# A graph-attention layer: each 2 MB adjacency block requested as four column quarters

**Profiler page.** The page is one execution under the profiler, slowest core; times in us unless marked ns, Lnnn a source line. Parts: engine busy times, 40 slices in busy tenths (PEclk is TensorE's granted clock), DMA queues, the critical chain, the costliest instruction groups (busy, mean ns, idle before and its releaser), DMA issues.

```text
span 445.9 us, 5279 instructions
## 1 busy us (share of the span) xinstructions
PE 308.8 (69%) x1700; PEld 215.7 (48%) x1700; DVE 280.6 (63%) x593; ACT 236.8 (53%) x287; POOL 254.0 (57%) x283
## 2 busy tenths in 40 slices
PE   0869465565766787944996388897781887868880
PEld 0646233153543745821674155666561254747660
DVE  4844223596586857953771686999963899785110
ACT  1567176737445588474965676960373006241640
POOL 7111657777777776773077775775577727750001
PEclk9989759659889698996899599999796598998997
DMA  8989899989888887899968997952582114640000
GB/s 240 341 288 331 294 413 373 355 322 335 321 275 294 329 321 287 266 364 391 336 235 306 389 368 267 344 160 75 211 289 76 46 35 126 87 126 2 24 24 12
DMA packets 43838, 107.87 MB, mean 242 GB/s; under 512 B 10969, under 2 KB 33679, under 8 KB 39456
## 3 DMA queue, kind: packets, MB, share of 16 engines
q1 hardware_dynamic: 27552, 82.52, 50.2%
q0 software_dynamic: 11712, 24.77, 18.3%
q10 hardware_dynamic: 4544, 0.21, 0.7%
HBM read 109.47 MB, written 8.52 MB: 265 GB/s over the span
## 4 chain that ended last, share of the span: by engine, by line
DVE 22%; issue 19%; PE 18%; DMA 17%; POOL 15%; ACT 7%; POOLq 1%; SPq 0%; DVEq 0%; ACTq 0%
POOL slots L541 12%; DMA adj_sb<-in_adj 11%; PE ps L1428 3%; ACT mask L638 3%; DVE pv L1091 3%; DVE sc L1036 3%; DVE prod L1029 3%; PE ps L1337 3%; PE ps L1378 3%; DMA slots<-kv_table,idx 3%; POOL adj_sb L541 3%; PE ps L1316 2%; DMA kv_table<-slots 1%; DVE xn L858 1%; PE ps L1422 1%
## 5 line engine op out<-in xcount | busy, mean ns | idle before, releaser
L541 POOL DMA_INDIRECT slots<-kv_table,idx x208 | 207.8, 999 | 100.2 <-issue 64.5
L638 ACT ACTIVATE mask<-adj_sb 128x4096 bf16<-128x4096 int32 x32 | 115.5, 3611 | 36.5 <-DMA adj_sb<-in_adj 36.5
L1337 PE MATMUL ps<-mask,ident_w 128*128 128x512 bf16 x256 | 71.3, 429 | 51.2 <-ACT mask L638 30.6
L1378 PE MATMUL ps<-ident,pv 128*128 128x128 f32 x628 | 81.8, 294 | 20.4 <-DVE pv L1091 20.4
L1378 PEld LDWEIGHTS ps<-ident,pv 128*128 128x128 f32 x628 | 79.9, 210 | 26.8 <-issue 21.8
L1029 DVE TENSOR_TENSOR prod<-slots,ps 128x2304 f32<-128x2304 f32 x16 | 40.9, 2554 | 54.2 <-DMA slots<-kv_table,idx 53.3
L1337 PEld LDWEIGHTS ps<-mask,ident_w 128*128 128x128 bf16 x256 | 25.8, 106 | 84.7 <-issue 38.1
L1036 DVE TENSOR_REDUCE sc<-prod 128x144 f32<-128x2304 f32 (+2 forms) x18 | 44.6, 2478 | 0.2
L1091 DVE TENSOR_TENSOR pv<-slots,ps 128x1152 f32<-128x1152 f32 x32 | 41.9, 1350 | 0.5
L1414 PE MATMUL ps<-xnT,w_sb 128*128 128x512 f32 (+1 forms) x72 | 34.9, 633 | 1.8 <-ACT xnT L631 1.8
L1428 PEld LDWEIGHTS ps<-w_sb,gT 128*128 128x128 f32 x272 | 33.6, 198 | 3.9 <-issue 3.8
(11 more groups left out here) (175 smaller groups left out, 426.8 us busy)
## 6 DMA issues: line engine op xcount, KB each, us to landing
adj_sb<-in_adj SPq DMA_DIRECT2D x32, 2048.0 KB, 10.0
slots<-kv_table SPq DMA_DIRECT2D x16, 256.0 KB, 6.1
slots<-kv_table,idx POOLq DMA_INDIRECT x208
kv_table<-slots SPq DMA_DIRECT2D x3, 1024.0 KB, 9.7
xs<-in_x SPq DMA_DIRECT2D x4, 512.0 KB, 7.2
out_rows<-res SPq DMA_DIRECT2D x8, 256.0 KB, 3.9
q_table<-qs SPq DMA_DIRECT2D x1, 2048.0 KB, 16.1
kv_table<-slots SPq DMA_DIRECT2D x2, 512.0 KB, 6.7
```

The lines of the kernel that those rows point to most:

```text
L541: pool.indirect_dma_start(out=dst, out_offset=None, in_=table, in_offset=bass.IndirectOffsetOnAxis(ap=row.bitcast(U32), axis=0), bounds_ch ...
L638: act.activation(mask[:, j, :], adj_sb[:, j, :], ACT.Square, accum_out=degree[:, b:b + 1]).then_inc(s_mask, 1)
L1337: pe.matmul(bank, ident_w[:, q, :], mask[:, b % 2, QW * q + SEG * i:QW * q + SEG * (i + 1)], start=(q == 0), stop=False)
L1378: last = pe.matmul(ps[:, ATT, P * i:P * (i + 1)], pv[:, u % 2, n * i + s, :], ident[:, :], start=(s == 0), stop=(s == n - 1))
```

**Timings so far.**

| | before |
|---|---|
| time, median of 3 | 445.85 us |
| profiled execution: time / span | 447.65 us / 445.9 us |
| granted TensorE clock, mean | 0.875 |
| busy: PE / DVE / POOL / ACT | 308.8 / 280.6 / 254.0 / 236.8 us |
| HBM read / written | 109.47 / 8.52 MB |
| chain of waits: share of DVE / issue / PE / DMA / POOL / ACT | 22 / 19 / 18 / 17 / 15 / 7% |
| chain: the adjacency transfers' share | 11% |

**Computes.**

```python
qkv = layer_norm(x, g1, be1) @ w_qkv
q, k, v = (qkv[:, 0], qkv[:, 1], qkv[:, 2])          # after reshape(n, 3, HEADS, HEAD_DIM)
scores = jnp.einsum('nhd,mhd->hnm', q, k) * SCALE
mask = (adj != 0)[None, :, :]
scores = jnp.where(mask, scores, -jnp.inf)
attn = jax.nn.softmax(scores, axis=-1)
out = jnp.einsum('hnm,mhd->nhd', attn, v).reshape(n, DIM)
x = x + out @ w_proj + b_proj
h2 = layer_norm(x, g2, be2)
ff = jax.nn.gelu(h2 @ w1 + b1) @ w2 + b2
return x + ff
```

**Modification.** Each of the 32 loads in `load_adj` becomes four loads of 1,024 columns each, with the same semaphore; the wait in `make_mask` asks for four times the count. The mask is still made of the whole block at once.

```diff
+ADJ_PARTS = 4
...
             def load_adj(b):
                 wait_past(sp, s_mask, b - 1)
-                sp.dma_start(adj_sb[:, b % 2, :], adj_rows[b, :, :]).then_inc(s_adj[b % 2], 16)
+                for part in range(ADJ_PARTS):
+                    cols = slice(N // ADJ_PARTS * part, N // ADJ_PARTS * (part + 1))
+                    sp.dma_start(adj_sb[:, b % 2, cols], adj_rows[b, :, cols]).then_inc(s_adj[b % 2], 16)
...
-                act.wait_ge(s_adj[j], 16 * (b // 2) + 16)
+                act.wait_ge(s_adj[j], 16 * ADJ_PARTS * (b // 2 + 1))
```

**Effect.** The kernel now needs 2.1% more time.

The kernel takes 455.18 us (median of 4 runs, 454.0 to 455.52) against 445.69 us before (4 runs): a ratio of 1.0206, 95% interval 1.0180 to 1.0232, so 9.5 us slower. The profiled execution's span grows from 445.9 to 453.8 us, 7.9 us.

The account below looks back on a forecast made before the run. The prediction saw the kernel alternate between exposed adjacency transfers and gathers with arithmetic. Waits (5 us) and requests (1 to 2 us), less gathers (3 to 4 us), made about 3 us slower; it predicted 448 us, 80% between 438 and 459.

Parts of the forecast that it names:

- The sum of the terms: Whole kernel: 5 us over exposed waits plus 1 to 2 us for requests, less 3 to 4 us from gathers: about 3 us slower.
- The cost of more packets: Adjacency queue: about 13,800 more packets at an estimated 16 ns each cost 14 us on each engine, 0.45 us per block.
- the rate of the best slice: Adjacency packets on the DMA engines: assumed 413 GB/s over 16 engines, so their 67.1 MB take 2,600 engine-us.
- The exposed waits: ScalarE's masks: 12 of 32 end idle time on the block's transfer, 36.5 us together; added packets cost 5 us over them.
- The requests: Three further requests per block, 0.33 us each, delay the last quarter 1 us only where the queue would run dry; 1 to 2 us added.
- The gain from gathers: Gathers on the chain: smaller packets let their rows in sooner, giving 3 to 4 us back.

**Why the prediction was right and where it was wrong.**

The cause of the 9.5 us is that a block's last bytes arrive later after its load is first requested, on a loop that often has nothing to spare, and SyncE's longer requests are the part of it that the runs show. A load is requested when the mask two blocks earlier is made, and the next mask of that buffer waits for all of the load. Averaged over blocks 3 to 31, the last byte came 9.2 us after the first request before the change and 10.2 us after it (9.9 us when it was run again). ScalarE's wait for blocks grew from 36.5 to 50.7 us.

Each of three runs that did a part of this was slower than the kernel before. With the 4 KB packets in one request the kernel took 449.6 us and with four requests of whole rows 449.0 us, against 446.4 us beside them; with three 4-byte requests ahead of each whole block it took 453.1 us against 446.5 us. From the first request to the last byte they took 9.6, 9.4 and 9.6 us (one trace each). The whole change took 455.2 us against 445.7 us, and 453.2 us against 446.5 us when it was run again.

Two things stay open. What small packets cost by themselves is not isolated, because the one request in 4 KB pieces also took SyncE 0.28 us more; at the price of the three small requests, 6.6 us for 0.85 us, that alone would be 2.2 of its 3.2 us (an estimate). And whether the two costs only add is not settled: the two ratios give 1.1% together and the whole change 1.6 to 2.1%, but the interval of the repeat begins at 1.0%.

Point by point:

- **Direction and time.** The forecast was slower, 448 us with a range of 438 to 459, with a chance of 0.47 for slower. The time lies within the range, which is 21 us wide, so that says little for the mechanism. The sum of the terms, about 3 us, would have given 449 us. The loss is three times that sum and four times what 448 us allows for.
- **The cost of more packets was sized well, in part by luck.** The prediction worked out 16 ns for each added packet and 14 us on each DMA engine. From the packet records, 4,096 packets took 2,778 us together (678 ns each) and the 16,384 of after 3,010 us (184 ns each): 57 ns more per row, 19 ns per added packet. With the completion writes, the queue's time grew by 15.3 us per engine. The luck is in the 16 ns: they were what was left when the adjacency packets were given 2,600 us, the rate of the best slice. With the 2,778 us that they took, the same sum leaves about 9 ns. At the median a 16 KB packet takes 613 ns and a 4 KB packet 159 ns, so four cost 23 ns more. The Trainium skill (DMA: Bandwidth & Descriptors, section "Why small descriptors are slow (HBM only)") gives a fixed overhead of about 3 cycles per packet beside 32 bytes per cycle. By that, as an estimate with the 613 ns as its measure of a cycle, the three added packets would cost 11 ns, and the trace has 23 ns.
- **The exposed waits were sized too small.** Taking 0.45 us for each of 12 waits gave 5 us. That supposed that a block would be late only by its own packets. Its last byte came 1.0 us later (0.7 us when run again), and ScalarE's wait for blocks grew by 14 us, over 13 waits. The lag arose early: between 47 and 95 us, where the DMA engines had been busy 96 to 100% of the time, the rate fell from 383 to 313 and from 370 to 336 GB/s, and mask 8 (counted from 0) started 7.0 us late. With only the first nine blocks in quarters that lag arose too (7.2 us), and shrank to 2.5 us by the last mask. With the later blocks in quarters as well, the last mask was 7.6 us late.
- **The requests were sized too small.** The prediction took 1 to 2 us, from 0.33 us for each further request, reckoning that requests matter only where the queue runs dry. A request took 0.43 us at the median, and the last of a block's four left 1.6 us after the first (mean of blocks 3 to 31). At the start they are on the chain of waits: the last request of block 4 left at 53.95 us, where the whole block had been requested at 48.18 us, and mask 4 started 5.2 us late. Between 47 and 65 us the DMA engines had been busy all the time (share 1.00), so the cost was not bound to a dry queue. Four requests of whole rows cost 2.7 us at the median, and three 4-byte requests ahead of each whole block, 0.85 us of SyncE's time, cost 6.6 us (ratio 1.0156, 1.0111 to 1.0201). SyncE mostly waits for masks; but once the mask is made, what SyncE does before the block is requested stands on the loop.
- **The gain from gathers did not come.** The prediction took 3 to 4 us back because rows would land sooner among smaller packets. VectorE's wait for them is 53.3 us before and after. Single landings on the chain are shorter (6.73 and 7.57 us against 9.10 us), but two stand there instead of one.

**What to carry to other kernels.**

Where the consumer waits for the whole of a transfer, cutting the transfer adds request time, and packet time on the queue, to the path between "buffer free" and "data there". Whether a consumer that starts on the first part would win it back was not tried here. Look at the loop that a double buffer makes (consume, request, land, consume): an engine that waits most of the time still stands on it with whatever it does between the release and the request. And a delay that arises in a stretch where the transfers run back to back is given back by later slack only so far as the change does not use up that slack too: here the lag at the last mask was 2.5 us with the later blocks whole and 7.6 us with them cut.

**What was not expected of the hardware.**

- The time of a request on SyncE depends on its shape: 0.33 us for 128 whole rows of 16 KB, 0.61 us for the same rows in four pieces, 0.59 us for every fourth row whole, and 0.25 us for 4 bytes. Four requests of a quarter of the columns each took 0.43 us at the median.
- Three 4-byte requests ahead of each block, 0.85 us of SyncE's time, cost as much as the whole change beside them (453.09 and 453.18 us), while the adjacency queue's time stayed at 50.2% of the span. What brings so little request time to 6.6 us stays open.
